# The last chunk of a down projection: weights held on chip, the second token half as two quarters, and the statistics of its last layernorm on TensorE

## The diff under test

The token half 0 to 511 stays one part; the half 512 to 1023 becomes two parts of 256 columns (`LAST`), so that the 16 feature tiles are gone through three times. The weights of the first four pairs of tiles stay in the ring, those of the other four go to a buffer of their own (`WD2`, in space that the Strassen forms have left), and neither is loaded again. The stored partial sum is scaled by ScalarE ahead of the product (`y_scale`, three tiles ahead), and one VectorE operation scales the product and adds it. In the last part the sums over the tiles are no longer formed on VectorE: TensorE multiplies each bf16 tile and each tile of squares by a bf16 matrix of 1/2048 into PSUM (`tile_stat`), two tiles behind the down products. The normalization of a part runs during the products of the next (`PAIR_AT`). Of the last part, tiles 0 to 7 are accumulated in device memory; tiles 8 to 15 get x1 from a copy read back earlier (`XBQ`), are added on VectorE and stored plainly from another queue.

```diff
@@ -40,7 +40,7 @@
 GSEQ = {"2": 0, "1": 1, "5": 2, "7": 3, "6": 4}
 VB, UB, PBK = (0, 1, 2), (3, 4, 5), (6, 7)
 DB = (0, 2, 3, 5)
-PAIR_AT = (20, 22, 23, 25, 26, 28, 29, 31)
+PAIR_AT = [(20, 23, 26, 29, 32, 33, 34, 36), (37, 38, 39, 40, 41, 42, 43, 44)]
 
 
 def inproj_groups():
@@ -83,7 +83,8 @@
 UI = {x: i for i, x in enumerate(SU)}
 K_SU = 4 * NF
 K_DP = K_SU + NU
-NK = K_DP + 2 * OP
+NK = K_DP + OP // 2
+LAST = [(0, 512), (512, 256), (768, 256)]
 EARLY, LATE = inproj_groups()
 INP = {g: i for i, g in enumerate(EARLY + LATE)}
 INP_BANK = {g: i % 4 for i, g in enumerate(EARLY)}
@@ -197,7 +198,10 @@
     GSUM = [REG(f"GSUM{i}", O_F + 40960 + 10240 * i, 128, 5 * 1024, BF16) for i in range(2)]
     FR = REG("FR", O_F + 51200, 128, 2 * NF * 512, BF16)
     BT = [REG(f"BT{i}", O_F + 61440 + 2048 * i, 128, 2 * 512, BF16) for i in range(2)]
-    XR = REG("XR", O_F, 128, DT * TOUT, F32)
+    WD2 = REG("WD2", O_F, 128, OP // 2 * 4096, BF16)
+    T2H = REG("T2H", O_F + 32768, 128, DT * 512, F32)
+    T2Q = [REG(f"T2Q{i}", O_F + 32768 + 16384 * i, 128, DT * 256, F32) for i in range(2)]
+    XBQ = REG("XBQ", O_X, 128, 9 * 7 * 256, F32)
     XNF = REG("XNF", O_XN, 128, DT * T // 2, F32)
     GF = [REG("GF0", O_S, 128, 512, F32), REG("GF1", O_M1, 128, 512, F32)]
     SN = [[REG(f"SN{i}_{k}", o, 128, 512, F32) for k, o in enumerate(t)] for i, t in enumerate(
@@ -210,6 +214,9 @@
     MBE = REG("MBE", O_S, 128, 512, BF16)
     INVE = REG("INVE", O_S + 1024, 128, 512, BF16)
     VARE = REG("VARE", O_S + 2048, 128, 512, F32)
+    MB5 = REG("MB5", O_M1 + 1024, 128, 256, BF16)
+    INV5 = REG("INV5", O_M1 + 1536, 128, 256, BF16)
+    VAR5 = REG("VAR5", O_M1 + 3072, 128, 256, F32)
     T1E = [REG(f"T1E{i}", O_S + 4096 + 1024 * i, 128, 512, BF16) for i in range(2)]
     SQE = [REG(f"SQE{i}", O_S + 6144 + 1024 * i, 128, 512, BF16) for i in range(2)]
 
@@ -260,8 +267,33 @@
             return YW(t % 2, t)
         return FU(24 + t // 2, 6 if t % 2 else 1)
 
-    def XRW(w, j):
-        return XR[:, j * TOUT + 512 * w:j * TOUT + 512 * w + 512]
+    def YEQ(ph, t):
+        if ph == 0:
+            return YE(0, t)
+        return YE(1, t)[:, 256 * ph - 256:256 * ph]
+
+    def TZ(ph, t):
+        if ph == 0:
+            return T2H[:, 512 * t:512 * t + 512]
+        return T2Q[ph - 1][:, 256 * t:256 * t + 256]
+
+    def T1Q(t):
+        if t < 14:
+            return FUS[:, 5 * 3584 + 256 * t:5 * 3584 + 256 * t + 256]
+        return T1E[t % 2][:, 0:256]
+
+    def XB(t):
+        c0 = (((24 + t - 8) % 9) * 7 + 6) * 256
+        return XBQ[:, c0:c0 + 256]
+
+    def YGAP(i):
+        return GAP(2 * (i // 2 % 4) + i % 2)[:, 0:LAST[i // DT][1]]
+
+    def WD(o, half, k):
+        if o < OP // 2:
+            return QA(N_FF + 2 * (K_DP + o) + half, k)
+        c0 = (2 * (o - OP // 2) + half) * 2048 + 1024 * k
+        return WD2[:, c0:c0 + 1024]
 
     def QA(n, k):
         return RT(n)[:, 1024 * k:1024 * k + 1024]
...
@@ -386,8 +422,9 @@
                 if c > 0 and o + 2 < OP:
                     part_in(c, o + 2)
 
-        for i in range(2 * OP):
-            h, o = divmod(i, OP)
+        for i in range(3 * OP):
+            ph, o = divmod(i, OP)
+            c0, n = LAST[ph]
             g = 2 * (i % 4)
             if i == 0:
                 e.wait_ge(y_st[0], 16 * 12)
@@ -396,14 +433,25 @@
             if i == 2:
                 e.wait_ge(fuse_vec, 4 * (QP - NF))
             if i >= 4:
-                e.wait_ge(y_act, 2 * (i - 4) + 2)
-            e.dma_start(out=gaps[:, g:g + 2, 288:800], in_=y_half[o][:, :, h, :]).then_inc(ye_ld[i % 4], 16)
+                e.wait_ge(dp_vec, 2 * (i - 4) + 2)
+            e.dma_start(out=gaps[:, g:g + 2, 288:288 + n],
+                        in_=y_half[o][:, :, c0:c0 + n]).then_inc(ye_ld[i % 4], 16)
+            if i == 2 * OP:
+                e.wait_ge(d_mm, NU)
+                e.wait_ge(x1_st, 256)
+                e.dma_start(out=xbq[:, 6:9, 6, :], in_=o_dr[:, 8:11, 768:1024]).then_inc(xb_in, 16)
+                e.dma_start(out=xbq[:, 0:5, 6, :], in_=o_dr[:, 11:16, 768:1024]).then_inc(xb_in, 16)
+        for j0 in range(8, DT, 2):
+            e.wait_ge(nrm_add, 32 + j0 - 8 + 2)
+            e.dma_start(out=o_dr[:, j0:j0 + 2, 768:1024],
+                        in_=t2q_sb[1][:, j0:j0 + 2, :]).then_inc(fin_st, 16)
+        e.wait_ge(fin_st, 64)
 
     ring_src = [d_win[t] for t in range(DT)] + [d_bw, d_cw]
     ring_src += [d_wout[t] for t in list(range(8)) + [14, 15]]
     unit_src = [d_wgu[q, k] for _ in range(2) for q in range(NF) for k in range(2)]
     unit_src += [d_wd[x, o] if kind == "d" else d_wgu[x, kind == "u"] for kind, x, o in SU]
-    unit_src += [d_wd[QP // CH - 1, o] for _ in range(2) for o in range(OP)]
+    unit_src += [d_wd[QP // CH - 1, o] for o in range(OP // 2)]
     for src in unit_src:
         ring_src += [src[:, 0:2048], src[:, 2048:4096]]
...
@@ -436,21 +484,32 @@
         for k in range(NK - R // 2):
             if k < K_SU:
                 e.wait_ge(fl_mm, 2 * k + 2)
-            elif k < K_DP:
+            else:
                 e.wait_ge(c_mm, k - K_SU + 1)
                 e.wait_ge(wsum_vec, 5 * (k - K_SU + 1))
-            else:
-                e.wait_ge(dp_mm, 2 * (k - K_DP) + 2)
             ring_load(N_FF + 2 * k + R)
             ring_load(N_FF + 2 * k + R + 1)
+        e.wait_ge(d_mm, NU)
+        for i in range(OP // 2):
+            for half in range(2):
+                c0 = (2 * i + half) * 2048
+                e.dma_start(out=WD2[:, c0:c0 + 2048],
+                            in_=d_wd[QP // CH - 1, OP // 2 + i][:, 2048 * half:2048 * half + 2048]
+                            ).then_inc(wd_in[i], 16)
         e.wait_ge(x1_st, 256)
-        for w in range(2):
-            for j0 in range(0, DT, 2):
-                e.wait_ge(nrm_mul, 16 * (2 + w) + j0 + 2)
-                e.dma_start(out=o_dr[:, j0:j0 + 2, 512 * w:512 * w + 512],
-                            in_=xr_sb[:, j0:j0 + 2, 512 * w:512 * w + 512],
+        for j0 in range(0, DT, 2):
+            e.wait_ge(nrm_mul, 32 + j0 + 2)
+            e.dma_start(out=o_dr[:, j0:j0 + 2, 0:512], in_=t2h_sb[:, j0:j0 + 2, :],
+                        accum_op=ALU.add).then_inc(t2_out[j0 // 8], 16)
+        for ph in (1, 2):
+            c0 = LAST[ph][0]
+            for j0 in range(0, DT if ph == 1 else 8, 4):
+                e.wait_ge(nrm_mul, 32 + 16 * ph + j0 + 4)
+                e.dma_start(out=o_dr[:, j0:j0 + 4, c0:c0 + 256], in_=t2q_sb[ph - 1][:, j0:j0 + 4, :],
                             accum_op=ALU.add).then_inc(out_st, 16)
-        e.wait_ge(out_st, 256)
+        e.wait_ge(t2_out[0], 64)
+        e.wait_ge(t2_out[1], 64)
+        e.wait_ge(out_st, 96)
 
     def scalar_program(e):
         e.dma_start(out=SIGA, in_=d_a).then_inc(a_in, 16)
@@ -669,32 +728,49 @@
 
         act_table(e, "natural_log_exp_and_others")
 
-        def down(i):
-            w, t = divmod(i, DT)
+        def y_scale(i):
+            ph, t = divmod(i, DT)
+            e.wait_ge(ye_ld[i // 2 % 4], 16 * (i // 8 + 1))
+            e.activation(out=YGAP(i), in_=YGAP(i), func=AF.Identity,
+                         scale=(SDC if ph else NSD)[:, t:t + 1]).then_inc(y_act, 1)
+
+        def y_square(i):
+            ph, t = divmod(i, DT)
             e.wait_ge(dp_vec, i + 1)
-            e.activation(out=YE(w, t), in_=GAP(2 * (i // 2 % 4) + i % 2), func=AF.Identity,
-                         scale=(SDC if w else NSD)[:, t:t + 1]).then_inc(y_act, 1)
-            e.wait_ge(y_act, i + 1)
-            if i >= 2:
+            if ph == 2 and t >= 2:
+                e.wait_ge(fs_mm, t - 1)
+            elif i >= 2:
                 e.wait_ge(yq_vec, i - 1)
-            e.activation(out=SQE[i % 2], in_=YE(w, t), func=AF.Square).then_inc(ysq_act, 1)
-
-        def last_rstd(c):
-            e.wait_ge(yst_mm, c - 3)
-            if c == 5:
+            e.activation(out=SQE[i % 2][:, 0:LAST[ph][1]], in_=YEQ(ph, t),
+                         func=AF.Square).then_inc(ysq_act, 1)
+
+        def last_rstd(ph):
+            c, n = 4 + ph, LAST[ph][1]
+            mb, inv, var = ((MBE, INVE, VARE), (MB5, INV5, VAR5), (MBE, INVE, VARE))[ph]
+            p = pb[(6, 6, 1)[ph]][:, 0:n]
+            if ph == 2:
+                e.wait_ge(fs_mm, DT)
                 e.wait_ge(nrm_mul, 48)
-            e.copy(out=MBE, in_=pb[6][:, 0:512]).then_inc(ch_mean, 1)
-            e.activation(out=VARE, in_=pb[6][:, 0:512], func=AF.Square).then_inc(ch_act, 1)
+            else:
+                e.wait_ge(yst_mm, ph + 1)
+            e.copy(out=mb[:, 0:n], in_=p).then_inc(ch_mean, 1)
+            e.activation(out=var[:, 0:n], in_=p, func=AF.Square).then_inc(ch_act, 1)
             e.wait_ge(ch_var, c + 1)
-            e.activation(out=VARE, in_=VARE, func=AF.Ln).then_inc(ch_act, 1)
+            e.activation(out=var[:, 0:n], in_=var[:, 0:n], func=AF.Ln).then_inc(ch_act, 1)
             e.wait_ge(ch_act, 3 * c + 2)
```

(189 more changed lines are left out.)

## The computation

```python
x = L0_attn_x                                   # (4, 2048, 2048)
x = x + _layernorm(_L0_attn_ref(_layernorm(x), ...))
x = x + _layernorm(_L0_ffn_ref(_layernorm(x), ...))

def _layernorm(x, axis=-1, eps=1e-5):
    m = jnp.mean(x, axis=axis, keepdims=True)
    v = jnp.var(x, axis=axis, keepdims=True)
    return (x - m) / jnp.sqrt(v + eps)

def _L0_ffn_ref(x, w_gate, w_up, w_down, s_gate, s_up, s_down):   # HIDDEN 2048, INTER 8192
    gate = jax.nn.silu(_qmatmul(x, w_gate, s_gate))     # int8 weights, one scale a column
    up = _qmatmul(x, w_up, s_up)
    return _qmatmul(gate * up, w_down, s_down)
```

## Where the time went without the edit

| | before |
|---|---|
| time, median of 3 runs | 1649.97 us (1632.34 to 1769.58) |
| the profiled execution's own time | 1631.41 us |
| its span, slowest core | 1629.9 us (1620.5 to 1629.9) |
| TensorE (PE) busy | 1538.0 us, 94% |
| VectorE (DVE) busy | 993.8 us, 61% |
| ScalarE (ACT) busy | 389.0 us, 24% |
| share of PE in the chain that ended last | 92% |

### Its profile

One profiled execution on the slowest core, in us unless ns is written; L12 is line 12 of the kernel. 1 busy time (PEld: TensorE's weight loads), 2 busy tenths in 40 slices (PEclk: granted clock), 3 DMA queues, 4 the chain that ended last, 5 costly groups with the idle time before them and its releaser, 6 DMA issues.

```text
span 1629.9 us, 23359 instructions; the slowest of 8 cores (1620.5 to 1629.9 us)
## 1 busy us (share of the span) xinstructions
PE 1538.0 (94%) x7368; PEld 722.3 (44%) x7368; DVE 993.8 (61%) x1732; ACT 389.0 (24%) x660; POOL 156.1 (10%) x278
## 2 busy tenths in 40 slices
PE   4899989999999999999999999999999999999980
PEld 2456643444444444444444444444444444444430
DVE  5442254288654776556676777677677766655583
ACT  2343101243312222112222211222211122223430
POOL 0010000001111010100100101001001000011122
PEclk8999999999999999999999999999999999999995
DMA  8545314153543222452222486322237722236687
GB/s 206 126 64 94 52 19 72 27 182 135 202 147 111 78 104 104 177 186 78 91 91 78 155 278 222 120 78 88 94 129 262 255 104 104 78 109 217 212 176 114
DMA packets 78677, 212.74 MB, mean 131 GB/s; under 512 B 6224, under 2 KB 12752, under 8 KB 78560
## 3 DMA queue, kind: packets, MB, share of 16 engines
q0 software_dynamic: 41392, 143.21, 30.8%
q1 hardware_dynamic: 36304, 67.64, 11.7%
q10 hardware_dynamic: 864, 0.39, 0.1%
HBM read 127.93 MB, written 41.94 MB: 104 GB/s over the span
## 4 chain that ended last, share of the span: by engine, by line
PE 92%; DMA 3%; issue 2%; DVE 1%; ACT 1%; SPq 0%; DVEq 0%; POOL 0%; ACTq 0%; POOLq 0%
PE pb L1413 59%; PE pb L1474 7%; PE pb L1369 7%; PE pb L1323 6%; PE pb L1229 6%; PE pb L1268 3%; DMA XT<-xT 2%; DMA RING<-w_in_t 1%; PE pb L1217 1%; PE pb L1254 0%; PE pb L1306 0%; PE pb L1297 0%; PE pb L1285 0%; DVE XP L816 0%; PE pb L1295 0%
## 5 line engine op out<-in xcount | busy, mean ns | idle before, releaser
L1413 PE MATMUL pb<-XF,GSUM 128*128 128x512 bf16 x1344 | 299.9, 379 | 1.8 <-DVE SN L1025 1.8
L1413 PE MATMUL pb<-FUS,GSUM 128*128 128x512 bf16 x960 | 212.1, 379 | 0.0
L1413 PE MATMUL pb<-XN,GSUM 128*128 128x512 bf16 x896 | 211.7, 379 | 0.1
L1413 PE MATMUL pb<-XF,RING 128*128 128x512 bf16 x896 | 203.2, 379 | 1.4 <-DVE FUS L913 1.4
L1413 PEld LDWEIGHTS pb<-XF,GSUM 128*128 128x128 bf16 x1344 | 131.4, 98 | 160.6 <-issue 2.3
L665 ACT COPY SN<-pb 128x512 f32<-128x512 f32 x80 | 46.9, 586 | 468.0 <-PE pb L1413 468.0
L413 POOL DMA_DIRECT2D RING<-wgu_q x144 | 75.9, 532 | 746.5 <-PE pb L1413 284.2
L1413 PEld LDWEIGHTS pb<-FUS,GSUM 128*128 128x128 bf16 x960 | 93.9, 98 | 113.3
L1413 PEld LDWEIGHTS pb<-XF,RING 128*128 128x128 bf16 x896 | 87.6, 98 | 107.3 <-issue 1.9
L1413 PEld LDWEIGHTS pb<-XN,GSUM 128*128 128x128 bf16 x896 | 87.6, 98 | 106.0 <-issue 0.5
L1369 PE MATMUL pb<-XN,RING 128*128 128x512 bf16 x512 | 112.5, 379 | 1.8 <-DVE FR L913 1.2
(11 more groups left out here) (143 smaller groups left out, 1706.2 us busy)
## 6 DMA issues: line engine op xcount, KB each, us to landing
RING<-wgu_q POOLq DMA_DIRECT2D x144, 512.0 KB, 4.1
RING<-wd_q POOLq DMA_DIRECT2D x80, 512.0 KB, 4.7
y_part<-XNF SPq DMA_DIRECT2D x24, 1024.0 KB, 4.5
XNF<-y_part SPq DMA_DIRECT2D x16, 1024.0 KB, 7.1
RING<-w_in_t POOLq DMA_DIRECT2D x16, 512.0 KB, 14.0
out_xT<-XT SPq DMA_DIRECT2D x16, 512.0 KB, 3.4
XNF<-y_part SPq DMA_DIRECT2D x16, 512.0 KB, 5.6
out_xT<-XR POOLq DMA_DIRECT2D x16, 512.0 KB, 11.2
```

The lines of the kernel that those rows point to most:

```text
L1413: m = e.matmul(pb[bank][:, 0:512], wt[:, p * 128:(p + 1) * 128], rhs(u, f, p), start=start and p == 0, stop=stop and p == 7, skip_group_ch ...
```

## Measured

The edit saved 0.53% of the run time.

| | before | changed |
|---|---|---|
| time, median of 14 runs | 1632.63 us | 1624.75 us |
| ratio of the changed kernel to the kernel before | | 0.9947, 95% interval 0.993 to 0.9964 |
| span of the profiled execution, slowest core | 1629.9 us | 1622.7 us (core 0) |
| spans of the 8 cores | 1620.5 to 1629.9 us | 1603.4 to 1622.7 us |

The kernel is 0.53% faster, about 9 us, and not the 20 us of the sum. In some executions of each kernel the cores of one die or of both ran at a lower granted clock and took longer (up to 1928.9 us); the ratios, and all times of the experiments, leave those out. The changed kernel's table of cores (span, granted TensorE clock) shows something new: the cores lie in two groups.

What follows compares the result with a forecast made beforehand. TensorE was taken to bound the stage until 1581.9 us, with 48 us of serial tail behind. With the last down product near 1589 and a shorter tail, the end came near 1610 instead of 1629.9; likeliest 1613 us, range 1602 to 1635.

Steps and rivals of the forecast that it cites:

- the 20 us of the sum: Whole kernel: the forecast terms added up to an end near 1610 us instead of 1629.9, 20 us less.
- the reloads of weights that are gone: DMA engines during the down products: dropped reloads leave room for the first 6.3 MB of accumulation, 41 us, before the end.
- the last statistics product at 1591 us: End of the down projection: last down product near 1589 us, two statistics products at 1591, deviation at about 1593.5.
- 256-column products: TensorE, second token half: 112 ns each with the weight load hidden, 512 of them 57 us instead of 55.
- the strongest way to a slower kernel: TensorE: 98 ns weight loads not hidden behind 107 ns products, 56 us more, about 1668 us; chance of slower 0.04.
- The tail behind the last statistics product: After 1591 us: only 256 columns left, VectorE work to 1604, last stores landing by about 1608, end near 1610.
- the 121.5 that the forecast implied: Last down-projection chunk in us, first product to last statistics product, which the forecast put at 1591 us.
- the two fp32 statistics products: TensorE, second part: fp32 statistics add about 2 us, halved from 3.8 us for 512 columns.

## Looking back

### Why the direction was right and the gain less than half of the forecast

**The main cause.** The changed kernel is about 9 us faster than the kernel before (ratio 0.9947) because its end behind the last statistics product shrank from 40 to 18 us, while that product itself came later, by 14 us on the slowest core: TensorE stood waiting for work that waited for loads of the stored partial sums. The last chunk of the down projection, from its first product to the last statistics product, took 120.8 us before (1469.5 to 1590.3 us) and 134.9 us on the slowest core after (1469.7 to 1604.6). With eight pairs of partial sums in flight instead of four it took 119.9 us (1472.2 to 1592.1), and the kernel 1612.3 to 1613.1 us, ratio 0.989. So the wait cost about 9 us of the metric, half of the 18 us that are gained without it. Of the 15 us between 119.9 and 134.9, 11 are waits of TensorE (12.6 us in all against 1.6). Most of the rest is the clock behind them: where TensorE had been idle, the granted clock was 0.56 of full speed from 1560 to 1570 us and 0.76 from 1570 to 1580, means between the levels of 1.2 GHz (0.50) and 2.4 GHz, and the first 16 products took 3.41 us instead of 1.76. With eight pairs it was 1.00 from 1540 to 1590 us.

**What the forecast put in its place.** It said that the reloads of weights that are gone leave the DMA engines room for the first 6.3 MB of accumulating stores, and left it there: it counted bytes against time, took the loads of partial sums as free, and so had the last statistics product at 1591 us, no later than before. That step failed: it came at 1604.6. The stores did drain in time: no wait for one lies in the chain that ended last. But beside them a load of 256 KB took 11.7 us (median, slowest core) instead of the 4.8 us that one of 512 KB had taken before. With the accumulating stores of tokens 0 to 511 taken out, the same loads took 3.0 us, no engine waited for them, and the kernel took 1612.6 us.

**Why slower loads hurt only now.** In the kernel before, the accumulating stores began at 1555.9 us, and only the last load of partial sums ran beside them. It took 10.4 us and no engine waited for it, as that kernel gave a load 24 us (four pairs of buffers, tiles of 3.46 us, and the wait only at the addition). In the changed kernel the stores began at 1541.0 us on the slowest core, and seven loads were issued from 1551.0 us on. The change also about halved the time of a tile, kept four pairs of buffers, and had ScalarE ask three tiles ahead in its fixed order: about 8 us. ScalarE then waited 28.1 us on the slowest core; VectorE's sums waited for its squares, and TensorE, in its own fixed order, waited 9.8 us for these sums at the statistics products of the second part. Moving ScalarE's request from three tiles ahead to one, with loads and buffers as they were, took 1618.8 us (ratio 0.9929).

**The read-back of x1.** Issuing this 1 MB before the stores instead of among them took 1619.5 us (ratio 0.993). ScalarE's waits for loads before 1575 us shrank from between 7.6 and 16.7 us to between 1.1 and 6.9, but those behind it grew from between 3.4 and 11.4 us to between 5.9 and 13.5. With the read-back in place and the first half's accumulating stores left out, there were none. So the first wait, the longest of the changed kernel, took both, and with the read-back alone no engine waited for a load.

**The terms that held.** 256-column products cost 110 ns each where 112 were forecast, with the 98 ns of their weight loads hidden; the strongest way to a slower kernel, loads that don't hide, didn't occur. The tail behind the last statistics product was forecast at 19 us and took 18 (1604.6 to 1622.7). Without the waits, the chunk took 119.9 us against the 121.5 that the forecast implied. One small term was too large: the two fp32 statistics products, put at 2 us for 256 columns from 3.8 us for 512 at the end of the kernel before. Inside the running stream the two of the first half, with 512 columns, took 1.73 us (0.87 and 0.86), and with eight pairs in flight the two for 256 columns took 0.9. At the end of the kernel before, where TensorE had been idle, the granted clock was 0.73 of full speed from 1580 to 1590 us and 0.50, the lower level of 1.2 GHz, from 1590 us on.

**What slowed the loads.** With the first half's accumulating stores left out, loads of partial sums issued by SyncE landed in 3.0 us, and beside those stores, issued by GpSimd, in 11.7 us (medians on the slowest core of each). The Trainium skill, "DMA: Bandwidth & Descriptors", section "Issuing engines are not separate DMA queues", says that transfers started by different engines run on the same 16 DMA engines and interleave. These two medians agree with it.

### What to carry to other kernels

When tiles are made smaller, every ring of buffers covers less time, even where its bytes suffice: before halving a tile, compare buffers x tile time, less the tiles by which some in-order engine asks ahead, with the landing time of the load beside the traffic that the change itself puts there. Room on the DMA engines by bytes says nothing about the landing time of one load. Half-empty buffers were the cheapest cure here: filling them gave 9 us without one byte more to move. And an idle stretch of TensorE can cost more than its length: here the products behind it ran at a lower clock.

### What the runs showed of the hardware

In the changed kernel one core of a pair (0 and 1, 2 and 3, 4 and 5, 6 and 7) was 4 to 17 us longer than the other, in every pair of each of 11 runs; in the kernel before it was 0.2 to 8.6 us, in 12 runs. In the profiled run the core that came to the chunk earlier, counted from its own first instruction, was the shorter in three pairs: core 5 began the chunk at 1465.1 us and core 4 at 1472.5, core 7 at 1468.0 and core 6 at 1475.1, core 2 at 1469.8 and core 3 at 1472.3; cores 0 and 1, 0.4 us apart, were both long. How far apart the cores of a pair started is not in these traces. With eight pairs in flight, in two runs, the cores of a pair differed by 3.6 to 8.6 us. That the two cores of a pair delay each other's transfers fits this but is not shown: no run with one core of a pair idle was made. The Trainium skill, "HBM Reference", section "Specifications (TRN2)", says that the two cores of a domain share its bandwidth, about 358 GB/s for each. What a core moved here while the loads were late, 153 to 193 GB/s on core 0 between 1550 and 1570 us, is well below it. A limit on the bytes counted here is therefore not what these rows show; whether accumulating stores load the memory beyond these bytes is open.
